# A fetch hint on the back edge of the loop over the heads

**Trace summary.** How to read it: one execution, slowest core, us unless ns; L and a number is a source line. 1 busy time by engine, 2 the same in 40 slices (tenths; PEclk the granted TensorE clock), 3 DMA queues, 4 the chain that set the end, 5 groups by cost and what they waited for, 6 DMA issues and landing times. The chain is left out here.

```text
span 4503.9 us, 93131 instructions
## 1 busy us (share of the span) xinstructions
PE 4191.7 (93%) x28800; PEld 3452.7 (77%) x28800; DVE 3191.3 (71%) x7067; ACT 2112.3 (47%) x4768; POOL 1994.5 (44%) x3111
## 2 busy tenths in 40 slices
PE   8999799999999999999999999999999999997999
PEld 6777587777777777777777777777777777775887
DVE  4444577777777778878787878787887887885222
ACT  3333455555555555555555555555555555553111
POOL 3444444444444444444444444444444444452000
PEclk9999899999999999999999999999999999997999
DMA  3333411111111111111221111111111111113443
GB/s 134 135 135 134 132 39 39 38 38 38 38 38 38 38 39 38 38 38 38 75 75 38 38 38 38 38 38 38 38 38 38 38 38 38 38 29 96 142 142 119
DMA packets 371609, 271.61 MB, mean 60 GB/s; under 512 B 153456, under 2 KB 284528, under 8 KB 369360
## 3 DMA queue, kind: packets, MB, share of 16 engines
q1 hardware_dynamic: 368848, 261.29, 21.1%
q0 software_dynamic: 2560, 8.39, 0.5%
HBM read 209.85 MB, written 59.77 MB: 60 GB/s over the span
## 5 line engine op out<-in xcount | busy, mean ns | idle before, releaser
L1052 DVE SCALAR_TENSOR_TENSOR conv<-y,tap,conv 128x512 f32<-128x512 f32 x1152 | 1054.0, 915 | 16.2 <-ACT y L1186 7.0
L1240 PE MATMUL bank<-hx_hi,w_lo 128*128 128x512 f32 x2048 | 903.9, 441 | 122.5 <-DVE Tn L1044 122.5
L1240 PE MATMUL bank<-hx_hi,w_hi 128*128 128x512 f32 x2048 | 922.1, 450 | 21.7 <-DMA hx_lo<-xT_lo_d 21.7
L1240 PE MATMUL bank<-hx_lo,w_hi 128*128 128x512 f32 x2048 | 917.0, 448 | 0.0
L921 POOL TENSOR_TENSOR masked<-LT,mask 128x256 f32<-128x256 f32 x512 | 473.1, 953 | 267.2 <-DVE LT L1071 267.2
L1240 PEld LDWEIGHTS bank<-hx_hi,w_lo 128*128 128x128 f32 x2048 | 393.3, 192 | 207.2 <-issue 173.9
L940 POOL TENSOR_TENSOR oG<-oT,gT 128x512 f32<-128x512 f32 x128 | 164.9, 1288 | 767.3 <-ACT oT L1203 767.3
L1240 PEld LDWEIGHTS bank<-hx_hi,w_hi 128*128 128x128 f32 x2048 | 393.8, 192 | 51.4 <-DMA hx_lo<-xT_lo_d 22.6
L897 POOL TENSOR_TENSOR prods<-Lb,Tc 128x28 f32<-128x28 f32 (+6 forms) x896 | 263.1, 294 | 338.5 <-ACT Lb L1170 276.8
L1240 PEld LDWEIGHTS bank<-hx_lo,w_hi 128*128 128x128 f32 x2048 | 395.8, 193 | 21.3
L1008 DVE SCALAR_TENSOR_TENSOR S<-S,gamma,bank 128x128 f32<-128x128 f32 x480 | 165.5, 345 | 310.7 <-PE bank L1327 300.1
(11 more groups left out here) (146 smaller groups left out, 9691.5 us busy)
## 6 DMA issues: line engine op xcount, KB each, us to landing
gamma<-gamma_d SPq DMA_DIRECT2D x128, 258.0 KB, 3.4
alpha<-alpha_d SPq DMA_DIRECT2D x128, 256.0 KB, 3.7
oT_d<-oG SPq DMA_DIRECT2D x128, 256.0 KB, 2.4
o_raw<-oT_d SPq DMA_DIRECT2D x32, 1024.0 KB, 6.8
gu_raw<-in_gate_up SPq DMA_DIRECT2D x17, 1408.0 KB, 6.3
dn_raw<-in_down SPq DMA_DIRECT2D x17, 512.0 KB, 4.6
x_in<-in_x SPq DMA_DIRECT2D x8, 1024.0 KB, 9.3
w_raw<-in_Wk SPq DMA_DIRECT2D x32, 256.0 KB, 3.1
```

The lines of the kernel that those rows point to most:

```text
L1052: dve.scalar_tensor_tensor(out=conv[:], in0=y[i][Y_AT[(g + 2) % 4]][:, j:j + GT], scalar=tap[:, i, j:j + 1], in1=conv[:], op0=ALU.mult, op ...
L1240: last = pe.matmul(dst, a[:, i, k], b[:, k, cols], start=(j == 0), stop=(j == 3 * KC - 1))
```

**Timings so far.**

- time, median of 3 runs: 4500.01 us (4498.6 to 4505.71)
- profiled execution: 4505.5 us, span 4503.9 us
- TensorE matmul busy: 4191.7 us, 93%
- VectorE busy: 3191.3 us, 71%
- ScalarE busy: 2112.3 us, 47%
- GpSimd busy: 1994.5 us, 44%
- mean granted TensorE clock: 0.984
- instruction queues q14 and q8: 167 and 34 packets, 1.37 and 0.56 MB

**Reference program.**

```python
q = silu(causal_dwconv(x @ Wq, qcw, qcb))          # k and v alike; k also * 128 ** -0.5
alpha, beta = sigmoid(x @ Wa + ba), sigmoid(x @ Wb + bb)
def step(S, inps):                                  # one token, every batch and head
    qt, kt, vt, at, bt = inps
    err = einsum('bhvk,bhk->bhv', S, kt) - vt
    S = at * S - bt * (err[..., None] * kt[:, :, None, :])
    return S, einsum('bhvk,bhk->bhv', S, qt)
o = layernorm(scan(step, 0, ...)) * ln_w + ln_b
o = (o * sigmoid(x @ Wg)) @ Wo
out = x0 + o + moe(x)                               # x = layernorm(x0)
```

**Modification.** The loop of `turns` is opened through the program object, for the one engine, with `hint_back_edge=True`. This puts one prefetch hint for the closing branch at the top of every turn of the loop, on each of the four engines. Bounds, body and order of work are unchanged, and SyncE's loops are not touched.

```diff
@@ -694,7 +694,7 @@
             turn(eng, -1, 3, False, True, True, False)
             for g in range(GROUPS):
                 turn(eng, 0, g, True, True, True, g > 0)
-            with eng.Fori(1, NH - 1) as hh:
+            with nc.Fori(1, NH - 1, engines=bass.OrderedEngineSet([eng.engine]), hint_back_edge=True) as hh:
                 for g in range(GROUPS):
                     turn(eng, hh, g, True, True, True, True)
             for g in range(GROUPS):
```

**Forecast.** The prediction took TensorE to bound the kernel in the stage of the heads, with VectorE keeping it waiting at the loop's turn. 4500 - 76, with a little kept back, gave about 4426 us, range 4412 to 4484 us.

**After the run.** Run time went down by 2.3%.

The kernel with the hint takes 4395.18 us (4394.32 to 4396.33, four runs) against 4499.91 us before; the ratio is 0.9765 (95% interval 0.9748 to 0.9782). The forecast was 4426 us, range 4412 to 4484 us.

A forecast was written before the change was run, and what follows sets the result against it.

The forecast's parts named there:

- The main cause: At the turn of the head loop, VectorE stands idle before the next head's first AT, 95.2 us, keeping TensorE waiting.
- the 71 us: S clearing to next S update: 8.33 us over the back edge, 5.89 us into head 31; 2.44 us times 29.
- the stall-free head: Head 1, entered in line without a taken branch, 109.92 us, against 112.75 us for each of the 29 heads after it.
- The second estimate: Excess of the 29 later heads over head 1, 2.83 us each, 82 us in all.
- the price of a back edge: Loop's turn, heads 1 to 30: whole difference on the path that sets the end, 76 us taken off 4500 us.
- the load of the second batch: Reload within the 29 later heads, to which part of the 82 us may belong; no size given.
- the instructions at the loop's start are not there yet: VectorE's 28 "issue" waits at the loop's turn, 3.4 us each: semaphores signalled long before, the loop's first instructions still missing.
- The way to slower: TensorE's back edge: the hint's fetch pushes out needed instructions, stalling TensorE 3.4 us times 29, about 4530 us; slower had chance 0.06.

**Why the prediction was right in direction and too small.**

The kernel took 4395.2 us, 17 us below the range of 4412 to 4484 us. In the two traces the 29 heads behind a back edge take 106 us less: 61 us are VectorE's stall, 16 us are half clock of TensorE behind it, 4 us one stall of TensorE's own branch, 15 us a collision of GpSimd and VectorE in the second turn, and 10 us a loss of VectorE in the third.

**The main cause stands.** VectorE, not TensorE, is what paid for the back edge: its branch was followed by about 3.8 us without a next instruction in each of 29 heads, TensorE waited 2.0 us behind it in 28 of them, and the kernel ended that much later. With the hint on VectorE's loop alone the kernel took 4450.7 us against 4502.9 us, and with the hint everywhere but there 4494.2 us with VectorE's idle time of 95.5 us untouched. Directly, the stall was worth 29.2 - 27.1 = 2.1 us in a head, 61 us in all, against the 71 us that came from comparing one back edge with the entry to head 31. That head has no projections to do, and its S update comes 0.3 us earlier than in a loop head without a stall (5.89 and 6.18 us).

**The step that failed: the stall-free head.** The second estimate, 82 us, took head 1, 109.92 us, as a head that loses nothing, and held the difference of 2.83 us for the whole prize. The excess was read rightly, and 82 us is what it gave. But head 1 lost time as well: after the change every head takes 109.1 us. This 0.8 us in each of 29 heads is 24 us, and 82 + 24 = 106 us. So the price of a back edge, put at 76 us in the sum, was the term that was sized too small. The forecast kept 74 us, since it put part of the 82 us down to the load of the second batch. The 0.8 us are two losses far from the back edge:

- 0.35 us in the third turn, in VectorE's own code. The profile puts its copy of the taps down to a wait for ScalarE (16.4 us in 30 waits, then 6.0 us in 31), but VectorE's wait instruction had ended 0.40 us before the copy in all 29 heads, and with the hint it ends 0.04 us before. TensorE waited 0.47 us for R there: 14 of the 73.3 us of these waits stood in the third turn and 57 us behind the back edges. It goes with the fetching. An instruction packet started 0.7 to 3.6 us behind that copy in each head, and the third turn of an undisturbed head took 27.7 us with the hint on the other three engines, 27.35 us with it on VectorE alone, and 27.36 us without any hint in a kernel whose loop was moved so that its packets came at other places. How a fetch ahead costs the 0.4 us was not tried.
- 0.5 us in the second turn, which has nothing to do with fetching. GpSimd's masking started 0.02 us ahead of VectorE's convolution step, which then took 1.25 us and not 0.74 us. The hint is one instruction more at the top of GpSimd's loop, and with it the masking starts 0.07 us behind. With the hint on VectorE and TensorE the kernel took 4445.7 us; with one idle instruction added to GpSimd's loop in the place of a hint it took 4394.4 us. The trace before holds this loss only in its timeline, where the two starts stand side by side, and the prediction did not look there.

**Missed: what a short idle time does to TensorE's clock.** The prediction priced the stall by the time to the next S update in a head where the clock stayed full. In eleven of the 29 heads the granted clock stood at half, 1.2 GHz, for 3.4 us behind the wait, and each of these heads was about 1.4 us longer, some 16 us in all. So the 81 us of the first turn are 61 us of stall, 16 us of half clock behind it and some 4 us of the one head in which TensorE's own branch stalled. The 71 us had none of the last two and a stall taken 0.3 us too long; that the 82 us were larger was put down to the second batch, and it was the clock and TensorE's own stall. The clock also makes the parts not add up: the last 0.5 us of waiting in the second turn were worth 51 us once the stall was gone, 15 us directly and most of the rest by 14 stretches of 6.8 us at half clock in the second and third turns.

**Half right: "the instructions at the loop's start are not there yet".** They were not there, as the instruction packet in the gap shows, 2.1 us behind the branch. But the hint does not fetch them early. Before, five packets were fetched in every head; with the hint, none stands behind a back edge. The runs fit a loop that VectorE can hold and that it loses because fetching runs on past the branch, by a block of 128 instructions (8192 bytes) at a time. Moved to the start of a block, the loop of 389 instructions reached five instructions into its fourth block, and the stall stayed (3.6 us, 4515.2 us); cut to 378 instructions, three blocks, it ran without a hint and without a stall or a packet behind a back edge (0.3 us, 4459.3 us; this kernel left out 12 of 16 layer norm statistics). So the hint's work, worked out from these runs, is to keep the loop's start from being pushed out by code behind the loop that is not needed. That the branch is told of early and its target then fetched in time would have given the same first turn but left the packets.

**The way to slower did not come.** It was that TensorE's hint might cost TensorE a stall. The prediction took TensorE's back edge to cost nothing, and it was TensorE's loop that fell out now and then without a hint (in one head before the change, in six with the hint on VectorE alone, 3 to 4 us each). In the traces with its hint it never did.

**What to carry to other kernels.**

Count what a loop costs per turn against the same code entered in line, and against the shortest turn seen at all; but look for losses that the base itself has. An engine that can hold its loop body, but not with one more block fetched behind it, is worth the hint, and so is shortening the body by a few instructions; instruction packets in every turn of the loop, or none, tell whether the loop is being refetched. A body that does not fit at all was not run here. When GpSimd and VectorE start within 0.1 us of each other at a place that repeats, the order is a matter of one instruction, and it is worth moving it on purpose.

**What the runs showed of the hardware.**

- VectorE's instructions came in packets of 8192 bytes and TensorE's in packets of 16384. With the loop at a block's start the packets began after about 0, 8, 132, 258 and 386 instructions of the turn, which fits 128 instructions to a packet and one block fetched ahead. By this four blocks stayed resident on VectorE: three of code and the one ahead made no traffic behind the back edges, four and the one ahead refetched all five in every head. The Trainium skill ("Runtime: NRT & Kernel Launch", section "Instruction fetch mechanics") speaks of 512 instructions for most engines, which agrees, and of refills of 16 KiB, which on this queue is not what the packets measure. It also says that there is no instruction cache that benefits from locality and that a taken branch to a target outside the present window forces a fetch; the 3.9 us agree with the latter, while the loop of 390 instructions that went back 29 times without a packet behind the branch shows that a body which fits stays.
- Inside the loop, half clock of TensorE came in stretches of 3.4 or 6.8 us. It stood behind idle times of 1.4 us in the second turn, of 1.8 to 3.4 us at the back edge, in some heads and not in others with the same waits; with 0.9 us in the second turn and no wait at the back edge it never came inside the loop.
- What is left open: why GpSimd's masking comes 0.06 to 0.08 us later against VectorE's step with one more instruction 46 us ahead of it, why TensorE's loop was lost in some heads only, and why the 1.4 us of idle time brought half clock in one head before the change and in 11 to 14 once VectorE's stall was gone. All were seen, and none was tried further.
